# Two score groups of the next image ahead of the turns and gates of this one, with the zero row sent early

## The edit

TensorE computes score groups 0 and 1 of the next image right behind its last value projection, ahead of the turns and the gates, and group 2 between the two. ScalarE does the exponentials of groups 0 and 1 ahead of its copies of the turned tokens. The lengths of q and k and the bound are computed in the output projection, so the decision about the row maxima is taken earlier. GpSimd copies a row of zeros from DRAM into the q stack in mid-image, by a DMA of its own, and copies the row of maxima only where it is needed; VectorE's memset is gone. The last two value projections go to banks 4 and 6, the gates to bank 7, the turned tokens `yn` get the space of `xn_hi`, and VectorE normalises five token tiles in place of four. The loops over images of ScalarE, VectorE, SyncE and GpSimd are written out.

```diff
-STORES = 3 * 16
+STORES = 2 * 16
...
+V_BANKS = 0, 1, 4, 6
+NORM_DVE = 5
...
+        with nc.sbuf_tensor("yn", [P, KC, T], F32) as yn:
+            pass
...
-        yn = probs[:, Q_SLOT:Q_SLOT + KC, :]
...
             front(0)
-            with engine.Fori(0, B - 1) as it:
+            for it in range(B - 1):
                 back(it, True)
             back(B - 1, False)
...
                 pool.sem_inc(x_turn, 1)
-                pool.wait_ge(stored, it * STORES + STORES)
+                pool.wait_ge(gate_done, it + 1)
+                pool.wait_ge(ln_stored, it * 16 + 16)
                 pool.dma_start(t_sb[:], x_rows[bass.ds(it, 1)].rearrange("o p k n -> p (o k) n")).then_inc(x_again, 16)
 
+            row = q_st[STACK:STACK + 1, :, :].rearrange("o h (q n) -> o (h q) n", n=P).bitcast(F32)
+
             def row_of_maxima(it):
-                pool.wait_ge(neg_mx_ready, it + 1)
-                pool.sem_inc(x_turn, 1)
-                pool.dma_start(q_st[STACK:STACK + 1, :, :].rearrange("o h (q n) -> o (h q) n", n=P).bitcast(F32),
-                               neg_mx.bitcast(F32)).then_inc(max_row, 16)
-
-            with pool.Fori(0, B - 1) as it:
+                pool.wait_ge(no_max_ready, it + 1)
+                pool.sem_inc(no_max_seen, 1)
+                skip = pool.value_load(no_max[0:1, 0:1], min_val=0, max_val=1)
+                with pool.If(skip == 0):
+                    pool.wait_ge(zero_row, it * 16 + 16)
+                    pool.wait_ge(neg_mx_ready, it + 1)
+                    pool.dma_start(row, neg_mx.bitcast(F32)).then_inc(max_row, 16)
+                with pool.Else():
+                    pool.sem_inc(max_row, 16)
+
+            pool.memset(neg_mx.bitcast(F32), 0.0).then_inc(zeros_ready, 1)
+            pool.wait_ge(zeros_ready, 1)
+            pool.dma_start(zeros, neg_mx.bitcast(F32)).then_inc(zeros_out, 16)
+            pool.wait_ge(zeros_out, 16)
+            pool.dma_start(row, zeros).then_inc(zero_row, 16)
+            for it in range(B - 1):
                 row_of_maxima(it)
                 for_residual(it)
 
                 pool.wait_ge(h_done, it * UNITS + UNITS)
+                pool.dma_start(row, zeros).then_inc(zero_row, 16)
                 pool.dma_start(x_sb, x_rows[bass.ds(it + 1, 1)].rearrange("o p k n -> p (o k) n")).then_inc(x_in, 16)
             row_of_maxima(B - 1)
             for_residual(B - 1)
...
             def front_end(ia):
                 project_v(0, 1, 1)
-                project_v(0, 3, 2)
-                lengths(ia, 2)
-                lengths(ia, 3)
-                pe.wait_ge(v_done[0], ia * 4 + 1)
-                project_v(0, 0, 3)
                 pe.wait_ge(bound_ready, ia + 1)
                 pe.matmul(ps[:, 2, P:P + 1], ones, in_bound[:, 0:1], start=True, stop=True).then_inc(bound_mm, 1)
+                for pair in (2, 3):
+                    if ia:
+                        pe.wait_ge(t3_done, ia * 4 + pair - 4 - 1)
+                    project_v(0, V_BANKS[pair], pair)
 
             def front(ia):
                 group_means(ia)
...
+                    else:
+                        pe.wait_ge(gate_done, it + 1)
...
-            def back(it, ahead):
+            def begin(it):
+                pe.wait_ge(zero_row, it * 16 + 16)
                 pe.wait_ge(no_max_ready, it + 1)
                 pe.sem_inc(no_max_seen, 1)
                 skip = pe.value_load(no_max[0:1, 0:1], min_val=0, max_val=1)
                 with pe.If(skip == 0):
                     pe.wait_ge(v_done[0], it * 4 + 4)
                     row_maxima(it)
+                    pe.wait_ge(max_row, it * 16 + 16)
                 with pe.Else():
                     pe.sem_inc(max_mm, H * TT)
                     pe.sem_inc(max_t_mm, 1)
-                pe.wait_ge(max_row, it * 16 + 16)
-
-                pe.wait_ge(v_done[0], it * 4 + 4)
+
+                pe.wait_ge(v_done[0], it * 4 + 2)
                 score(it, 0)
                 score(it, 1)
-                if it:
-                    gates_to_tokens(it - 1)
-
-                pe.wait_ge(gate_done, it + 1)
-                score(it, 2)
+
+            def norm_to_gates(it, ahead):
+                if ahead:
+                    pe.wait_ge(v_done[0], it * 4 + 8)
+                pe.wait_ge(t3_done, it * 4 + 4)
+                pe.wait_ge(ln_done[1], it + 1)
+                pe.wait_ge(ln_act, it + 1)
+                for kc in range(KC):
+                    for tt in range(TT):
+                        mm = pe.transpose(ps[:, 4 + 2 * kc + tt // 4, (tt % 4) * P:(tt % 4) * P + P],
+                                          ln_tok[:, tt, kc * P:kc * P + P], ident)
+                    mm.then_inc(ln_t_mm[1], 1)
+                if ahead:
+                    pe.wait_ge(yn_ready, it * 2 + 1)
+                    score(it + 1, 2)
+                pe.wait_ge(yn_ready, it * 2 + 2)
+                for kc in range(KC):
+                    for j in range(G):
+                        mm = pe.matmul(ps[D * j:D * j + D, 7, 0:T // G], gw_sb[:, kc, :],
+                                       yn[:, kc, T // G * j:T // G * j + T // G], start=kc == 0, stop=kc == KC - 1,
+                                       tile_position=(0, D * j))
+                mm.then_inc(gate_mm, 1)
+
+            def back(it, ahead):
+                if it == 0:
+                    pe.wait_ge(v_done[0], it * 4 + 4)
+                    score(it, 2)
                 for n in range(0, NS, 2):
                     for m in (n + 3, n + 4):
                         if m < NS:
                             score(it, m)
                     values(it, n)
+                    if n == 0 and it:
+                        gates_to_tokens(it - 1)
 
                     if n == NS - SLOTS + 6:
                         pe.wait_ge(h_done, it * UNITS + 3)
...
+                    if ahead and tt == TT - 3:
+                        lengths(it + 1, 2)
+                        lengths(it + 1, 3)
                 if ahead:
                     front_end(it + 1)
-
-                pe.wait_ge(t3_done, it * 4 + 4)
-                pe.wait_ge(ln_done[1], it + 1)
-                pe.wait_ge(ln_act, it + 1)
-                for kc in range(KC):
-                    for tt in range(TT):
-                        mm = pe.transpose(ps[:, 4 + 2 * kc + tt // 4, (tt % 4) * P:(tt % 4) * P + P],
-                                          ln_tok[:, tt, kc * P:kc * P + P], ident)
-                    mm.then_inc(ln_t_mm[1], 1)
-
-                for kc in range(KC):
-                    pe.wait_ge(yn_ready, it * 2 + kc + 1)
-                    for j in range(G):
-                        mm = pe.matmul(ps[D * j:D * j + D, 5, 0:T // G], gw_sb[:, kc, :],
-                                       yn[:, kc, T // G * j:T // G * j + T // G], start=kc == 0, stop=kc == KC - 1,
-                                       tile_position=(0, D * j))
-                mm.then_inc(gate_mm, 1)
+                    begin(it + 1)
+                norm_to_gates(it, ahead)
 
             front(0)
+            begin(0)
             for it in range(B - 1):
                 back(it, True)
             back(B - 1, False)
...
-            def front_last_v(ia):
-                take_v(ia, 0, 3, 2)
-                take_v(ia, 0, 0, 3)
+            def exponential(it, n):
+                act.wait_ge(score_mm, it * NS + n + 1)
+                if n >= RING:
+                    act.wait_ge(pv_mm, it * (NS // 2) + (n - RING) // 2 + 1)
+                    act.wait_ge(dacc_done, it * UNITS * SUMS + sums_past(n - RING))
+                act.activation(probs[:, n % RING, :], two_banks(2 * (n % BANKS)), ACT.Exp,
+                               scale=QK_SCALE).then_inc(exp_done, 1)
+
+            def begin(it):
+                exponential(it, 0)
+                exponential(it, 1)
 
             def group_rstd(ia):
                 rstd_guess(gn_v_ready, gn_ln, gn_rstd_ready, ia, slice(0, KC))
...
+                if ahead:
+                    take_v(it + 1, 0, V_BANKS[2], 2)
+                    act.wait_ge(v_mm[0], it * 4 + 8)
                 act.wait_ge(norm_shift, it + 1)
-                if ahead:
-
-                    act.wait_ge(v_mm[0], it * 4 + 8)
-                for tt in range(TT // 2, TT):
+                for tt in range(NORM_DVE, TT):
                     ins = act.activation(ln_tok[:, tt, :], t_tok[:, tt, :], ACT.Identity, bias=small[:, 7, tt:tt + 1],
                                          scale=small[:, 5, tt:tt + 1])
                 ins.then_inc(ln_act, 1)
                 if ahead:
-                    front_last_v(it + 1)
+                    take_v(it + 1, 0, V_BANKS[3], 3)
+                    begin(it + 1)
                 for kc in range(KC):
                     act.wait_ge(ln_t_mm[1], it * 2 + kc + 1)
                     act.activation(yn[:, kc, :], two_banks(4 + 2 * kc), ACT.Copy).then_inc(yn_ready, 1)
...
+            def decide(ia):
                 dve.wait_ge(bound_mm, ia + 1)
```

(42 more changed lines are left out.)

## The program it belongs to

```python
# layer 0: attention over the 1024 positions of one image, 8 heads of 32
xn = _group_norm(xf, gn_w, gn_b)
qkv = einsum('oc,bct->bot', qkv_w, xn) + qkv_b
weight = softmax(einsum('bct,bcs->bts', q * scale, k * scale), axis=-1)
h = einsum('bts,bcs->bct', weight, v)
x = xf + einsum('oc,bct->bot', proj_w, h) + proj_b
# layer 1, on tokens t of 256 features
t = t + attn(_ln_t(t))        # exp features of q and k, context, division, Wout, bout
# routing: gates of the normalised tokens, 8 experts, the best 1024 tokens each
y = _ln_t(t)
gates = einsum('bnd,de->bne', y, gate_w)
t = t + moe(y, gates)         # sinkhorn, top_k, expert matmul, scatter, division
```

## The kernel as it stood

| what | value |
| --- | --- |
| time, median of 3 | 1677.92 us |
| time of the profiled execution | 1672.99 us |
| its span | 1671.3 us |
| TensorE busy | 1383.5 us (83%) |
| VectorE busy | 1193.4 us (71%) |
| ScalarE busy | 928.8 us (56%) |
| mean granted TensorE clock | 0.906 of full speed |
| scores: TensorE, 1024 matmuls | 327.6 us |
| exponentials of the scores: ScalarE, 512 | 491.1 us, 1034 ns each |
| probabilities times values: TensorE, 2048 matmuls | 278.8 us |
| GpSimd waiting for VectorE's zero row, 8 times | 623.5 us |

### Profiler output for the unedited kernel

How to read it: one execution, slowest core, us unless ns; L and a number is a source line. 1 busy time by engine, 2 the same in 40 slices (tenths; PEclk the granted TensorE clock), 3 DMA queues, 4 the chain that set the end, 5 groups by cost and what they waited for, 6 DMA issues and landing times. The chain is left out here.

```text
span 1671.3 us, 26215 instructions
## 1 busy us (share of the span) xinstructions
PE 1383.5 (83%) x9156; PEld 789.1 (47%) x9156; DVE 1193.4 (71%) x1970; ACT 928.8 (56%) x1234; POOL 59.8 (4%) x61
## 2 busy tenths in 40 slices
PE   4899999898999899999999999989999998311235
PEld 3436653565347533763376336643565355211124
DVE  4698759865887598757986698669866984577512
ACT  3684758475856585657756774668475855100002
POOL 1000000000000000000000000000000000000430
PEclk9899989998999999999999999999998999655557
DMA  4502450047004700372045303440146003300339
GB/s 138 127 1 64 111 158 1 31 110 191 1 26 105 176 26 26 77 163 68 1 102 122 109 1 86 111 136 1 51 111 170 1 1 77 119 0 0 139 67 361
DMA packets 62258, 140.59 MB, mean 84 GB/s; under 512 B 12816, under 2 KB 33040, under 8 KB 62096
## 3 DMA queue, kind: packets, MB, share of 16 engines
q1 hardware_dynamic: 52624, 106.88, 25.4%
q0 software_dynamic: 9472, 31.72, 5.8%
HBM read 35.80 MB, written 27.00 MB: 38 GB/s over the span
## 5 line engine op out<-in xcount | busy, mean ns | idle before, releaser
L811 ACT ACTIVATE probs<-ps 128x1024 f32<-128x1024 f32 x512 | 491.1, 1034 | 105.5 <-PE ps L488 99.6
L1150 DVE TENSOR_TENSOR dacc<-dacc,probs 128x1024 f32<-128x1024 f32 x320 | 368.8, 1217 | 2.1 <-ACT probs L811 2.1
L488 PE MATMUL ps<-q_st,k_st 97*128 97x512 f32 x1024 | 327.6, 444 | 22.8 <-DMA q_st<-probs 14.5
L488 PEld LDWEIGHTS ps<-q_st,k_st 97*128 97x128 f32 x1024 | 180.8, 197 | 258.4 <-ACT probs L811 179.3
L520 PE MATMUL ps<-probs,v_sb 128*32 128x512 f32 x2048 | 278.8, 617 | 0.0
L1119 DVE RECIPROCAL rec<-ps 128x512 f32<-128x512 f32 x32 | 107.4, 3357 | 56.8 <-PE ps L502 56.8
L1469 ACT ACTIVATE t_out<-rps 128x512 f32<-128x512 f32 x16 | 8.9, 595 | 218.4 <-PE rps L1457 194.3
L1147 DVE TENSOR_TENSOR dacc<-probs 128x1024 f32<-128x1024 f32 x64 | 73.8, 1195 | 36.6 <-ACT probs L811 19.7
L520 PEld LDWEIGHTS ps<-probs,v_sb 128*32 128x32 f32 x2048 | 44.4, 109 | 103.2 <-issue 78.8
L388 PE MATMUL ps<-xn_hi,w_hi 128*128 128x512 f32 x256 | 82.6, 404 | 8.9 <-DVE xn_lo L1062 8.3
L526 PE MATMUL ps<-h_sb,wp_sb 128*128 128x512 f32 x128 | 73.1, 712 | 18.5 <-DVE h_sb L1126 18.5
(11 more groups left out here) (212 smaller groups left out, 2082.9 us busy)
## 6 DMA issues: line engine op xcount, KB each, us to landing
q_st<-hi SPq DMA_DIRECT2D x256, 128.0 KB, 2.3
k_st<-hi SPq DMA_DIRECT2D x128, 128.0 KB, 2.3
q_st<-lo SPq DMA_DIRECT2D x128, 128.0 KB, 2.4
probs<-in_x POOLq DMA_DIRECT2D x8, 1024.0 KB, 5.5
k_st<-lo SPq DMA_DIRECT2D x64, 128.0 KB, 2.3
t_sb<-in_x POOLq DMA_DIRECT2D x8, 1024.0 KB, 5.3
t_rows<-t_tok SPq DMA_DIRECT2D x8, 1024.0 KB, 5.7
ln_rows<-t_sb SPq DMA_DIRECT2D x8, 1024.0 KB, 7.1
```

Source lines behind the costliest of these rows:

```text
L488: mm = pe.matmul(ps[:, 2 * (n % BANKS) + i, :], k_st[0:STACK + 1, h, kt * P:kt * P + P], q_st[0:STACK + 1, h, half * HALF:half * HALF + HA ...
L811: act.activation(probs[:, n % RING, :], two_banks(2 * (n % BANKS)), ACT.Exp, scale=QK_SCALE).then_inc(exp_done, 1)
L1150: ins = dve.tensor_tensor(acc, acc, probs[:, n % RING, :], ALU.add)
```

## On the chip

Change in run time: -2.5%.

The changed kernel takes 1636.03 us, the median of four runs (1631.23 to 1637.54), against 1677.45 us for the kernel before; the ratio is 0.9745 with a 95% interval of [0.9721, 0.9769]. The profiled execution took 1635.04 us. These lines of its page show the granted clock in 40 slices of the span, and the groups of the exponentials and of the scores (busy us, mean ns | idle us before, releaser).

The account below looks back on a forecast made before the run. The prediction took TensorE to bound the kernel at an image boundary, with 7.67 us lost there. Seven times 5.3 us saved is 37 us, and the first image may add 1 us: 1640 us from 1677.45, range 1624 to 1660.

Parts of the forecast that it names:

- 7.67 us lost at a border, of which about 5.3 come back, seven times: TensorE at image boundaries: 7.67 us idle falls to 2.0 to 2.5, saving about 5.3 at each of seven, 37 us.
- The argument that all borders were alike: GpSimd shows 11.96 us between its two transfers at the middle boundary and 12.31 at this one, so all seven are alike.
- The landing of the zero row as the largest loss, 4.97 us at a border: Between the last gate matmul and the next image's first score, TensorE loses 4.97 us to the zero row's landing.
- The written-out loops as a cost: Strongest way to a slower time: loading the written-out loops' instructions stalls each boundary by 8 us, giving 1697 us; slower 0.06.
- The idle time left at a border: TensorE at each image boundary after the change: 2.0 to 2.5 us idle in place of 7.67.
- The decision's read: Added on TensorE's path right behind the last value projection: reading the decision, which sits idle for 1.60 us on VectorE.
- The wait for the copied turns: Added on TensorE's path: about 1 us until ScalarE, with two exponentials ahead of it, has copied the turned tokens.
- The first image: Beyond the seven boundaries, the first image may add 1 us of saving.

## Review

### Why the prediction was right, and where its sum was not

The forecast was 1640 us with a range of 1624 to 1660; measured were 1636.03 us. Time, direction and range hold, but three of the steps behind them do not, so that the close number is in good part luck: idle time came back at well under half of what the sum has, and a faster clock, which the sum does not have, brought the larger part of the gain.

**Main cause.** Behind each image's last value projection TensorE goes straight on with scores of the next image, and all engines can follow it at once, as none has to return to the start of a loop. That removed idle time and kept TensorE's clock up: of 36.34 us saved over six images, 11.16 are idle time and 25.18 are the same matmuls running in less time. Both halves are needed. With scores 0 to 2 and their exponentials put back behind the turns and gates, the changed kernel took 1661.56 us. With VectorE's image loop alone put back, and everything else of the change kept, it took 1676.98 us (ratio to the kernel before 0.9997 [0.9975, 1.0019]): the whole gain gone.

**7.67 us lost at a border, of which about 5.3 come back, seven times.** This term was mis-sized and misnamed. It was read at the second border, which is the exception. From the end of the last value projection to the end of score group 4, TensorE idled there for 7.7 us before and 2.3 after, so 5.4 came back. At the other six borders it idled for 3.8 to 5.1 us before; nothing of it came back at the first, and 0.2 to 2.8 us at the others. At the fourth, idle time fell from 3.87 to 2.12 us, but turns and scores had run partly at half the clock, and 4.31 us of busy time were saved as well, most of it by running them at 1.00. Together that is 6.06 us. The argument that all borders were alike compared two DMA issues, 12 us apart at either border; equal distances hid unlike contents.

**The landing of the zero row as the largest loss, 4.97 us at a border.** This fell. In the kernel before, the row had landed at the second border 2.79 us ahead of the first score, and with the row sent early TensorE stood there even longer, 7.64 us in place of 4.97. At three of the other borders the scores did start within 0.05 us of the landing, behind 1.7 to 2.4 us of idle time; with the row early 0.95 to 1.35 us remained at the six, near the cost of reading the decision. So the landing was worth about 1 us at some borders and not 4.97 at each. The early zero row alone brought 1672.94 us, ratio 0.9972 [0.9941, 1.0003]. Part of what the shortened borders gave was probably taken back a few microseconds later by VectorE's loop: with the loops written out as well, the same kernel took 1663.77 us, ratio 0.9916 [0.9888, 0.9944].

**The written-out loops as a cost.** The forecast had them only as the strongest way to a slower time, at 8 us a border, and gave them no part in the gain. The sign was wrong. Alone they changed nothing clear of noise (1676.64 us, 0.9995 [0.9968, 1.0023]), but without them the rest of the change is worth nothing. With VectorE's loop alone put back into the changed kernel, VectorE stood for 3.7 to 6.1 us ahead of its first sums of an image, 30.1 us in six spells, and ScalarE waited for these sums for 30.5 us. TensorE stopped for 4.73 us at the fourth border and then ran at half the clock. In the kernel before, the slow border covered this: the same stops were there, but ScalarE waited for the sums for 1.3 us only. At the fourth border of that kernel VectorE's first sums started 4.73 us behind the gates' copy. The profile names the late exponentials as what ended the wait, but the third exponential, which these sums need, ended at 756.36 us, and they started at 758.75. The stop is the loading of instructions, as far as the traces can tell: a packet of the instruction queue q14 started 1.87 to 1.94 us ahead of the first sums behind 35 of 36 returns to the start of VectorE's loop in six kernels, and there was none in the four kernels without that loop. The profile shows no semaphore behind the stop. The Trainium skill, in "Runtime: NRT & Kernel Launch", section "Instruction fetch mechanics", says that instructions are prefetched in sequence only and that a taken branch out of the loaded pages must first fetch its target by DMA. By that rule, a jump back over VectorE's long image body costs a DMA at each border; the traces agree, with that packet at each return but one and the DMA engines 0.93 busy at the fourth border.

**The clock costs time by itself.** In the kernel before, with short matmuls of no use put into TensorE's waits at the borders and no wait removed, the granted clock stayed at 1.00 through the fourth border (0.69 before), and the kernel took 1669.82 us, ratio 0.9967 [0.9940, 0.9994], although it did more work. Its gain is small and barely clear of noise; VectorE's loop stood in the way there too. "TensorE: Matmul & The Clock Gate" of the Trainium skill, section "What's actually happening", tells of a gate that lets half of the clock's pulses through when TensorE has been little busy; the rows agree: turns of 3.50 us at the low clock, and of 1.91 to 1.97 us without the drop. Which waits bring the drop is not settled: behind the same waits of 1.68 and 0.2 us at the fourth border the clock fell in the kernel before and stayed up in the kernel with only the row early.

**What was right.** The idle time left at a border was forecast at 2.0 to 2.5 us, and 1.9 to 2.3 us were left at the five borders in the middle (4.4 and 3.7 at the first and the last). The decision's read costs TensorE 1.17 us at the fourth border and 1.38 at the second (1.60 forecast). The wait for the copied turns is 0.77 and 0.19 us at the fourth border (about 1 forecast). The first image gained 1.43 us up to its load of the next `x` (137.74 to 136.31; 1 forecast).

**What stays open.** The parts do not add up, as each uncovers the next: the row alone 0.9972, the row with the loops 0.9916 [0.9888, 0.9944], these with the early bound and new banks 0.9891 [0.9845, 0.9937], all with the order 0.9745. The two intervals given here overlap, so the early bound, the new banks and VectorE's fifth token tile are not shown to be worth anything apart from the rest; none of them was run alone. In the profiled executions the last image and the routing part together gained only 0.33 us (486.11 to 485.78), though the seventh border was shorter, too; the granted clock in that image's last 81 us was 0.87 against 0.92.

### What to carry to other kernels

Read more than one instance of a repeated border before multiplying, and compare the busy time of the same instructions beside the idle time: a matmul at half the clock is a wait that counts as busy. Before shortening a slow passage, look at what every other engine does under its cover, above all an engine that jumps back to its loop's start there, and take that away in the same change. A part that measures zero alone (the loops here) can still be what the other parts stand on.

### What the runs showed of the hardware

A return to the start of VectorE's long loop stopped VectorE for up to 6.2 us. Where the profile names nothing that it waited for ("issue" as the releaser), 20 stops in five kernels took 3.68 to 6.20 us. Each of them ended 1.87 to 1.91 us behind the start of an 8 KB packet of the instruction queue q14.

TensorE, whose program was written out in all kernels, had stops without a named releaser among the first scores or the turns at single borders: 4.97 us in the kernel before, 5.08 with the loops alone written out, 7.64 with the row alone, 7.37 with both and 6.55 with the order undone, all at the second border, and in the kernel after 2.50 at the first and 2.01 at the seventh. In each case a 16 KB packet of the instruction queue q8 had started 2.8 to 3.3 us before TensorE went on. No run tested whether it was what TensorE stood for, so the cause is not shown.

A kept clock reaches further than the border. In the kernel before, each of the six image periods had a mean granted clock of 0.96 or 0.97; in the kernel after, four in a row had 1.00, of which these are three (start and end, length, busy time (instructions) of TensorE, its weight loads, VectorE, ScalarE and GpSimd, granted clock, DMA share and GB/s):

```profile
475.87:643.57 167.70, 158.88 (x1115) 89.56 (x1115) 133.65 (x206) 114.05 (x151) 1.93 (x4) 1.00 0.33 83
643.57:811.07 167.50, 158.87 (x1115) 89.48 (x1115) 133.66 (x206) 113.93 (x151) 1.94 (x4) 1.00 0.33 83
811.07:978.76 167.69, 158.86 (x1115) 89.55 (x1115) 133.65 (x206) 114.03 (x151) 1.92 (x3) 1.00 0.33 83
```

The waits in mid-image, up to 2.3 us for VectorE's division ahead of the projection, are the same in both kernels (18.5 us in all in each); in the kernel before the clock fell behind them, in these periods it did not.
